# Down products of two expert tiles in one go: channels 0 to 127 on all rows, the last 64 of both tiles on the two halves of the rows

## The chip, the cores and the metric

The kernel runs on one core of one Trainium2 chip. The metric is the device time of one execution in microseconds (us). Everything is in float32. The engines' names in the profile are PE (TensorE, matmuls; PEld is its weight load), DVE (VectorE), ACT (ScalarE), POOL (GpSimd) and SP (SyncE, which only issues DMAs here).

## The reference, cut to what matters

One layer: a gated delta rule attention with 16 heads on 2048 tokens of 512 channels, a layer norm, and then a mixture of experts, of which this case is about:

```python
scores = jnp.einsum('bsd,ed->bse', x, w_gate_router)          # 8 experts
topk_scores, topk_idx = jax.lax.top_k(scores, 2)
topk_probs = jax.nn.softmax(topk_scores, axis=-1)
weights = jnp.sum(topk_probs[..., None] * jax.nn.one_hot(topk_idx, E, dtype=x.dtype), axis=-2)
gate = jnp.einsum('bsd,efd->bsef', x, w_gate_proj)            # f = 192
up = jnp.einsum('bsd,efd->bsef', x, w_up_proj)
hidden = jax.nn.silu(gate) * up
out = jnp.einsum('bsef,edf,bse->bsd', hidden, w_down_proj, weights)
```

The last product is the down product: each token's 192 hidden channels by a 192 x 512 matrix of its expert. After it comes a second layer norm.

## The kernel before

The attention part (lines up to 997) ends with 16 token tiles of 128 tokens in DRAM. `build_moe` then does three things.

**The output projection and the router (lines 1174 to 1197).** For each of the 16 token tiles, PE multiplies 16 heads by `W` (L1146, one matmul a head). DVE adds the input `xin` (L1371), does the layer norm and the router, and counts how many tokens each expert got so far. SP's program meanwhile loads `oT_d` tiles, the expert weights `wgu` and `wd` (one expert for each of the first 8 token tiles), and `xin`, all from one queue, in the order in which they are written.

**The expert tiles (lines 1243 to 1255).** Each token stands in two of 8 expert lists, and the lists are cut into `NET` = 39 tiles of 128 rows, each with one expert. Tile `s` goes through these steps, most of them double buffered by `s % 2`:

- SP loads its row numbers (`idx`, L1114), DVE makes `src` of them (L1472), POOL gathers the rows (`xg`, L1331).
- PE transposes them (`gathered_T`, 4 transposes, L1204), ACT copies the result to `xgT` (L1273).
- PE multiplies by gate and up (`gate_up`, 4 matmuls of 384 columns, L1214). ACT does the silu (L1288), DVE the product `hid` (L1482).
- PE transposes `hid` in two halves of 96 channels (`hid_T`, L1225), and ACT copies them to `hT` (L1279).
- PE does the down product in two matmuls of 96 rows (`down`, L1234); DVE copies the result (L1488), POOL scatters it to DRAM by `idx` (L1338).

The order on PE is written out by hand. An iteration `s` is: first half of `gate_up(s)`, `hid_T(s - 1)`, second half of `gate_up(s)`, `gathered_T(s + 1)`, `down(s - 1)`:

```python
for s in range(NET):
    e = nc.tensor.value_load(tab[0:1, 1, s:s + 1], min_val=0, max_val=E_ - 1)
    gate_up(s, e, range(0, 2))
    if s:
        hid_T(s - 1)
    gate_up(s, e, range(2, KD))
    if s + 1 < NET:
        gathered_T(s + 1)
    if s:
        down(s - 1, before)
    before = e
```

In iteration 0 there is no `down`. `gate_up(s + 1)` waits for ACT's copy of `xgT` (semaphore `c_x`), and on ACT that copy stands behind the silu of tile `s`.

**The end (lines 1293 to 1297 and 1499 to 1512).** Both rows of each token are read back, weighted, added, normed and written.

A float32 matmul is two records of PE in the trace, called passes here, each with a weight load of its own; a transpose is one. The third number pair of a PE row, such as 96*128, is rows by columns of the array in use.

## Time and profile before

| | |
|---|---|
| median of 3 runs | 2241.38 us (2239.17 to 2246.55) |
| the profiled execution: time, span | 2243.25 us, 2241.5 us |
| PE busy | 2097.5 us, 94% of the span |
| mean granted TensorE clock | 0.971 |
| DVE, ACT, POOL busy | 62%, 50%, 24% |
| output projection with router, DMA busy share from 1780 to 1820 us | 0.98 |
| expert tiles, from about 1981 to 2180 us | PE busy 193.4 of the 195 us from 1985 on |

The span runs from the first to the last instruction. The times of a row are from the start of the span. "Busy" adds up the instructions of an engine; a PE row's start to the next row's start is what it really took, since matmuls are pipelined and the shown end of one overlaps the next. The granted clock is a share of 2.4 GHz: 1.00 is full speed and 0.5 is 1.2 GHz.

### The profile page before, as it was taken

The page shows a single profiled execution, that of the slowest core. Times are in us where ns is not written, and L with a number is a line of the kernel's source. Part 1 is how long each engine was busy: PE and PEld are TensorE (multiplying, and loading weights), DVE is VectorE, ACT ScalarE, POOL GpSimd, SP SyncE. Part 2 cuts the span into 40 slices and gives each one's busy share as a digit, 9 for nine tenths or more (in the row PEclk, how much of TensorE's full clock was granted, in tenths as well). Part 3 has the DMA queues.
Part 4 walks back from the last instruction along what each step waited for, and adds up shares of the span by engine and source line. Part 5 has one row for each costly group of instructions (what it writes and reads, how often), then busy time and mean ns, then how long its engine had stood idle before and what let it go on. Part 6 is the DMA issues. An engine that isn't in the chain of part 4 may idle for free. (4 is left out here: it accounts for less than half of the span.)

```text
span 2241.5 us, 46952 instructions
## 1 busy us (share of the span) xinstructions
PE 2097.5 (94%) x17386; PEld 1290.8 (58%) x17386; DVE 1385.5 (62%) x3525; ACT 1117.8 (50%) x3675; POOL 533.4 (24%) x554
## 2 busy tenths in 40 slices
PE   8999999999999999999999999999988999869980
PEld 3566656575666566665657565666655545435540
DVE  3777676777777676867677777777752433322227
ACT  5565657575756566565747575665632000012222
POOL 0022213140312122221304131222213211123332
PEclk9999999999999899999999999999999999979995
DMA  4102031110102030202112010201122984223336
GB/s 176 50 12 62 12 94 69 38 58 11 59 10 80 25 99 11 62 16 53 53 54 95 11 60 9 62 12 59 53 93 75 205 205 114 66 62 109 104 97 223
DMA packets 132131, 157.84 MB, mean 70 GB/s; under 512 B 83761, under 2 KB 89521, under 8 KB 124994
## 3 DMA queue, kind: packets, MB, share of 16 engines
q1 hardware_dynamic: 124642, 134.37, 21.8%
q0 software_dynamic: 7264, 20.47, 2.9%
q8 instruction: 141, 2.31, 0.4%
q14 instruction: 84, 0.69, 0.1%
HBM read 110.87 MB, written 44.00 MB: 69 GB/s over the span
## 5 line engine op out<-in xcount | busy, mean ns | idle before, releaser
L229 PE MATMUL bank<-xb,W 128*128 128x512 f32 x1536 | 740.9, 607 | 8.2 <-DMA W<-in_w_qkvz 8.2
L263 DVE SCALAR_TENSOR_TENSOR acc<-raw,cw,acc 128x512 f32<-128x512 f32 x576 | 449.6, 783 | 68.6 <-ACT acc L252 59.4
L229 PEld LDWEIGHTS bank<-xb,W 128*128 128x128 f32 x1536 | 271.4, 192 | 227.3 <-issue 210.8
L232 PE MATMUL bank<-W,xb 128*128 128x512 f32 x512 | 240.6, 599 | 0.0
L985 POOL TENSOR_TENSOR o<-o,oin 128x512 f32<-128x512 f32 x32 | 44.2, 1382 | 514.7 <-DVE o L952 514.7
L985 POOL TENSOR_TENSOR o<-o,zs 128x512 f32<-128x512 f32 x32 | 43.7, 1365 | 484.2 <-DVE o L952 484.2
L249 ACT COPY hist<-bank 128x3 f32<-128x3 f32 x192 | 31.3, 163 | 240.4 <-PE bank L229 238.4
L232 PEld LDWEIGHTS bank<-W,xb 128*128 128x128 f32 x512 | 92.4, 190 | 96.1 <-issue 94.1
L252 ACT ACTIVATE acc<-bank,cw 128x512 f32<-128x512 f32 x192 | 135.4, 705 | 0.0
L1146 PE MATMUL bank<-W,xb 128*128 128x512 f32 x288 | 132.5, 611 | 0.3 <-PEq L521 0.3
L645 PE MATMUL bank<-qk 128*128 128x256 f32 x512 | 121.2, 380 | 1.1 <-DVE UP L875 0.9
L1214 PE MATMUL bank<-wgu,xb 128*128 x312 | 115.4, 493 | 1.5 <-ACT xb L1273 1.5
L875 DVE SCALAR_TENSOR_TENSOR UP<-bank,ak,UP 128x256 f32<-128x256 f32 x256 | 105.9, 476 | 14.1 <-PE bank L645 14.1
L251 ACT COPY raw<-bank 128x512 f32<-128x512 f32 x192 | 113.7, 592 | 0.0
L806 ACT ACTIVATE qse<-bank,gates 128x128 f32<-128x128 f32 x256 | 72.7, 367 | 79.8 <-PE bank L721 79.8
L645 PEld LDWEIGHTS bank<-qk 128*128 128x128 f32 x512 | 94.6, 190 | 25.8 <-issue 14.1
L217 DVE TENSOR_TENSOR_SCAN gb<-gb,apart 128x128 f32<-128x128 f32 x256 | 98.1, 450 | 0.0
L939 DVE SCALAR_TENSOR_TENSOR r<-bank,gates,vh 128x128 f32<-128x128 f32 x256 | 72.1, 344 | 41.8 <-PE bank L717 41.8
L813 ACT COPY y<-bank 128x512 f32<-128x512 f32 x64 | 37.5, 586 | 118.6 <-PE bank L728 118.6
L973 POOL TENSOR_TENSOR pw<-n2e,powe 128x4 f32<-128x4 f32 x64 | 64.4, 1007 | 132.1 <-DVE n2e L853 130.6
L897 DVE TENSOR_TENSOR tmp<-Zb,Ub 128x1 f32<-128x1 f32 (+14 forms) x240 | 72.3, 301 | 37.0 <-DMA Ub<-ub_d 21.9
L1146 PEld LDWEIGHTS bank<-W,xb 128*128 128x128 f32 x288 | 54.5, 196 | 61.1 <-issue 61.1
(202 smaller groups left out, 3930.5 us busy)
## 6 DMA issues: line engine op xcount, KB each, us to landing
xb<-in_xT SPq DMA_DIRECT2D x16, 1024.0 KB, 6.2
W<-in_w_qkvz SPq DMA_DIRECT2D x16, 1024.0 KB, 5.3
gb<-g_d SPq DMA_DIRECT2D x16, 1024.0 KB, 8.6
oT_d<-oT SPq DMA_DIRECT2D x64, 256.0 KB, 2.4
xb<-oT_d SPq DMA_DIRECT2D x11, 1024.0 KB, 8.3
x_d<-x SPq DMA_DIRECT2D x32, 256.0 KB
W<-y_d SPq DMA_DIRECT2D x32, 256.0 KB, 3.0
wgu<-in_w_gu SPq DMA_DIRECT2D x8, 768.0 KB, 15.7
```

The source lines that it names most:

```text
L217: ins = self.nc.vector.tensor_tensor_scan(line, line, self.apart[:, :], BEFORE, ALU.add, ALU.mult)
L229: mm = self.nc.tensor.matmul(b[:, :], self.W[:, u // HG, k, (u % HG) * P:(u % HG + 1) * P], x[:, k, :], start=k == 0, stop=k == KD - 1)
L232: mm = self.nc.tensor.matmul(b[:, :], x[:, k, u * P:(u + 1) * P], self.W[:, 3, k, :], start=k == 0, stop=k == KD - 1)
L251: self.nc.scalar.copy(rw[:, TAPS - 1:], b[:, :])
L252: self.nc.scalar.activation(ac[:, :], b[:, :], ACT.Copy, scale=self.cw[:, n // NB, u * TAPS + 3:u * TAPS + 4]).then_inc(self.a_p, 1)
L263: self.nc.vector.scalar_tensor_tensor(ac[:, :], rw[:, tap:tap + BT], self.cw[:, n // NB, u * TAPS + tap:u * TAPS + tap + 1], ac[:, :], ALU ...
L645: mm = nc.tensor.matmul(bank[4 + hp][:, (h % 2) * 2 * P:(h % 2 + 1) * 2 * P], kq[:, h, 0, tok], kq[:, h, :, tok], start=True, stop=True)
L806: ins = nc.scalar.activation(qse[:, h, :], bank[3][:, h * P:(h + 1) * P], ACT.Copy, scale=gates[:, s, Q_EG, c * HG + h:c * HG + h + 1])
L875: ins = nc.vector.scalar_tensor_tensor(UP[:, c, h, :, :], bank[4 + hp][:, (h % 2) * 2 * P:(h % 2 + 1) * 2 * P].rearrange("p (u i) -> p u i ...
L985: nc.gpsimd.tensor_tensor(of, of, zs[s % 2][:, c, :], ALU.mult).then_inc(p_u, 1)
L1146: mm = nc.tensor.matmul(bO[i % 4][:, :], oin[i % 3][:, h, :], wo[:, h, :], start=h == 0, stop=h == H - 1)
L1214: mm = nc.tensor.matmul(bGU[s % 2][:, 0:2 * FF], xgT[s % 2][:, k, :], wgu[:, bass.ds(e, 1), k, :].rearrange("p a n -> p (a n)"), start=k = ...
```

## The change

The down product of a tile is split into channels 0 to 127 (one matmul on all 128 rows of the array) and channels 128 to 191 (one matmul on 64 rows). It is done for two tiles together: first both long parts, then both short parts, that of the even tile on rows 0 to 63 and that of the odd tile on rows 64 to 127. Tile 38, the last, has no partner. What goes with it:

- `down(tiles)` is called in iterations 2, 4, ..., 38 for the two tiles before, and once more at the end; iterations with an odd `s` have none.
- `hid_T` transposes channels 0 to 127, and then, for an odd tile, channels 64 to 191 on all 128 columns (so that the last 64 come out on partitions 64 to 127), or, for an even tile, channels 128 to 191 on 64 columns.
- ACT copies the two parts with two instructions (`hT1`, `hT2`).
- The weights: `wd1` holds rows 0 to 127 for all experts (256 KB an expert where `wd` had 384 KB), loaded where `wd` was. Rows 128 to 191 are loaded by SP for each pair of tiles into `wd2` (two loads of 128 KB a pair, `load_w2`), between the loads of `idx`.
- DVE copies `idx` to `to`, which the scatters use, and SP's load of the next `idx` waits for `src` (`w_src`) in place of the scatters. DVE's copies of the results and POOL's scatters go by pairs too, and `source` stands ahead of them.
- The semaphore of `table` is merged with that of `slot`.

```diff
-    wd = sb("wd", [P, E_, 2, D])
+    wd1, wd2 = sb("wd1", [P, E_, D]), [sb(f"wd2{i}", [P, D]) for i in range(2)]
...
-                    sp.dma_start(wd[0:FH, i, :, :], w_dn[:, i, :, :]).then_inc(m_w, 16)
+                    sp.dma_start(wd1[:, i, :], w_dn[i, 0:P, :]).then_inc(m_w, 16)
...
             def load_idx(s):
                 if s >= NIDX:
-                    sp.wait_ge(m_y[(s - NIDX) % NY], ((s - NIDX) // NY + 1) * 16)
+                    sp.wait_ge(w_src, s - NIDX + 1)
...
+            def load_w2(s):
+                if s >= 4:
+                    sp.wait_ge(e_dn, s - 2)
+                for u, t in enumerate((s, min(s + 1, NET - 1))):
+                    e = nc.sync.value_load(tab[0:1, 1, t:t + 1], min_val=0, max_val=E_ - 1)
+                    sp.dma_start(wd2[s // 2 % 2][(low, high)[u], :],
+                                 w_dn[bass.ds(e, 1), P:FF, :].rearrange("a f n -> (a f) n")).then_inc(m_w2[s // 2 % 2], 16)
+
+            AHEAD = NIDX + NXG - 2
+            for s in range(NET + AHEAD):
+                if s < NET:
+                    load_idx(s)
+                if s in (3, 5):
+                    load_w2(s - 3)
+                if s >= 4 + AHEAD and s % 2 == 0:
+                    load_w2(s - AHEAD)
...
-                for j in range(2):
-                    mm = nc.tensor.transpose(bHT[s % 2][0:FH, j * P:(j + 1) * P], hid[s % 2][:, j * FH:(j + 1) * FH],
-                                             ident[:, :])
+                nc.tensor.transpose(bHT[s % 2][:, 0:P], hid[s % 2][:, 0:P], ident[:, :])
+                if s % 2:
+                    mm = nc.tensor.transpose(bHT[1][:, P:2 * P], hid[1][:, HB:FF], ident[:, :])
+                else:
+                    mm = nc.tensor.transpose(bHT[0][low, P:2 * P], hid[0][:, P:FF], ident[:, :])
                 mm.then_inc(e_ht, 1)
 
-            def down(s, e):
-                pe.wait_ge(c_ht, s + 1)
-                if s >= 2:
-                    pe.wait_ge(w_y, s - 1)
-                for j in range(2):
-                    mm = nc.tensor.matmul(bY[s % 2][:, :], hT[s % 2][0:FH, j, :],
-                                          wd[0:FH, bass.ds(e, 1), j, :].rearrange("p a n -> p (a n)"),
-                                          start=j == 0, stop=j == 1)
-                mm.then_inc(e_dn, 1)
+            def down(tiles):
+                pe.wait_ge(c_ht, tiles[-1][0] + 1)
+                if tiles[0][0]:
+                    pe.wait_ge(w_y, tiles[0][0])
+                for s, e in tiles:
+                    nc.tensor.matmul(bY[s % 2][:, :], hT1[s % 2][:, :],
+                                     wd1[:, bass.ds(e, 1), :].rearrange("p a n -> p (a n)"), start=True, stop=False)
+                pe.wait_ge(m_w2[tiles[0][0] // 2 % 2], (tiles[0][0] // 4 + 1) * 32)
+                for s, e in tiles:
+                    nc.tensor.matmul(bY[s % 2][:, :], hT2[(low, high)[s % 2], :], wd2[s // 2 % 2][(low, high)[s % 2], :],
+                                     start=False, stop=True).then_inc(e_dn, 1)
...
-                if s:
-                    down(s - 1, before)
-                before = e
+                if len(done) == 2:
+                    down(done)
+                    done = []
+                done.append((s, e))
             hid_T(NET - 1)
-            down(NET - 1, before)
+            down(done)
...
                 if s >= 2:
-                    act.wait_ge(e_dn, s - 1)
-                nc.scalar.copy(hT[s % 2][0:FH, :, :].rearrange("p j t -> p (j t)"), bHT[s % 2][0:FH, 0:2 * P]).then_inc(c_ht, 1)
+                    act.wait_ge(e_dn, s // 2 * 2)
+                nc.scalar.copy(hT1[s % 2][:, :], bHT[s % 2][:, 0:P])
+                nc.scalar.copy(hT2[(low, high)[s % 2], :], bHT[s % 2][(low, high)[s % 2], P:2 * P]).then_inc(c_ht, 1)
...
+                elif s % 2 == 0 and s:
+                    scatter(s - 2)
+                    scatter(s - 1)
...
+                nc.vector.tensor_copy(to[s % NTO][:, :], idx[s % NIDX][:, :])
```

PE's program before, in the expert tiles from the transposes of gathered rows on to the next tile's gate and up (L1204 is `gathered_T`, L1234 `down`, L1244 the load of the expert's number, L1214 `gate_up`; ISA rows set an address):

```order
L1204 MATMUL bank<-ident,xb 128x128 [waits c_x,m_xg1]
L1204 MATMUL bank<-ident,xb 128x128 x3
L1234 ISA [waits w_y,c_ht]
L1234 MATMUL bank<-wd,hT 128x512
L1234 ISA
L1234 MATMUL bank<-wd,hT 128x512
L1244 TENSOR_LOAD tab
L1244 ISA x2
L1214 ISA [waits w_hid,c_x]
L1214 MATMUL bank<-wgu,xb 128x384
```

Two down matmuls stand between the transposes and the `gate_up` that waits for their copy, in every iteration but the first.

PE's program of the change at the same place, in an iteration with an even `s` (L1223 is `gathered_T`, L1255 the long parts of `down`, L1259 the short ones, L1267 the load of the expert's number):

```order
L1223 MATMUL bank<-ident,xb 128x128 [waits c_x,m_xg1]
L1223 MATMUL bank<-ident,xb 128x128 x3
L1255 ISA [waits w_y,c_ht]
L1255 MATMUL bank<-wd,hT 128x512
L1255 ISA
L1255 MATMUL bank<-wd,hT 128x512
L1259 MATMUL bank<-wd,hT 128x512 [waits m_w21]
L1259 MATMUL bank<-wd,hT 128x512
L1267 TENSOR_LOAD tab
```

Four down matmuls stand there now, two long and two short, with a wait for the short parts' weights.

And in an iteration with an odd `s` (L1233 is `gate_up`, L1243 and L1247 are `hid_T` of an even tile):

```order
L1243 MATMUL bank<-ident,hid 128x128 [waits c_ht,w_hid]
L1247 MATMUL bank<-ident,hid 64x128
L1233 ISA
L1233 MATMUL bank<-wgu,xb 128x384
L1233 ISA
L1233 MATMUL bank<-wgu,xb 128x384
L1223 MATMUL bank<-ident,xb 128x128 [waits c_x,m_xg2]
L1223 MATMUL bank<-ident,xb 128x128 x3
L1267 TENSOR_LOAD tab
L1267 ISA x2
L1233 ISA [waits w_hid,c_x]
L1233 MATMUL bank<-wgu,xb 128x384
```

Nothing but the load of the expert's number is left between the transposes and the `gate_up` that waits for `c_x`.

## Rows read from the trace of the kernel before

**Rows 1.** Busy time by stretch: span part, engines, granted clock, DMA share, GB/s.

```profile
1780.00:1820.00 40.00, 34.52 (x103) 17.66 (x102) 11.79 (x64) 2.36 (x5) 6.37 (x8) 0.95 0.98 193
1985.00:2180.00 195.00, 193.42 (x696) 109.53 (x694) 42.46 (x113) 49.45 (x116) 71.11 (x73) 1.00 0.31 99
```

**Rows 2.** Groups by line on PE, 1975 to 2180 us: busy, mean ns | idle before.

```profile
L1214 PE MATMUL bank<-wgu,xb 128*128 x312 | 115.4, 493 | 1.5 <-ACT xb L1273 1.5
L1234 PE MATMUL bank<-wd,hT 96*128 x156 | 73.5, 594 | 0.5 <-ACT hT L1279 0.5
L1204 PE MATMUL bank<-ident,xb 128*128 128x128 f32 x156 | 23.9, 276 | 17.9 <-DMA xb<-x_d,src 17.9
L1225 PE MATMUL bank<-ident,hid 128*96 128x128 f32 x78 | 14.9, 272 | 0.0
```

**Rows 3.** Timeline of one expert tile: start, length, what [idle before].

```profile
2010.34 0.37 ACT L1279 COPY hT<-bank 96x256 f32<-96x256 f32 x1 [2.65 <-PE bank L1225]
...
2011.43 0.60 PE L1204 MATMUL bank<-ident,xb 128*128 128x128 f32 x4
...
2011.63 0.33 ACT L1288 ACTIVATE sg<-bank 128x192 f32<-128x192 f32 x1 [0.93 <-PE bank L1214]
...
2011.86 1.88 PE L1234 MATMUL bank<-wd,hT 96*128 x4
...
2012.06 0.59 ACT L1273 COPY xb<-bank 128x512 f32<-128x512 f32 x1
...
2013.58 1.46 PE L1214 MATMUL bank<-wgu,xb 128*128 x4
...
2014.88 0.38 PE L1225 MATMUL bank<-ident,hid 128*96 128x128 f32 x2
...
2016.39 0.60 PE L1204 MATMUL bank<-ident,xb 128*128 128x128 f32 x4
```

**Rows 4.** Timeline of iteration 0, the one that has no down product.

```profile
1987.33 0.60 PE L1204 MATMUL bank<-ident,xb 128*128 128x128 f32 x4
...
1987.96 0.58 ACT L1273 COPY xb<-bank 128x512 f32<-128x512 f32 x1
1988.69 1.55 PE L1214 MATMUL bank<-wgu,xb 128*128 x4 [0.77 <-ACT xb L1273]
```

**Rows 5.** Timeline of PE at the gates' projection: four 32-column parts of the array.

```profile
24.80 0.62 PE L349 MATMUL bank<-xb,g_w 128*32 128x512 f32 x2
24.81 0.62 PE L349 MATMUL bank<-g_x,g_w 128*32 128x512 f32 x2
25.25 0.60 PE L349 MATMUL bank<-xb,g_w 128*32 128x512 f32 x2
...
28.37 3.70 PE L232 MATMUL bank<-W,xb 128*128 128x512 f32 x8
```

**Rows 6.** Timeline of PE in the attention part: changes between parts and whole array.

```profile
155.23 1.12 PE L229 MATMUL bank<-xb,W 128*128 128x512 f32 x2
156.28 0.67 PE L695 MATMUL bank<-ZT,UP 64*64 64x64 f32 x8
156.89 1.12 PE L229 MATMUL bank<-xb,W 128*128 128x512 f32 x2
157.94 0.44 PE L676 MATMUL bank<-G,UP 32*32 32x32 f32 x16
158.31 0.68 PE L702 MATMUL bank<-Z,WL 64*64 64x64 f32 x8
```

**Rows 7.** Timeline in the output projection, where PE waits.

```profile
1811.39 0.69 DVE L1371 TENSOR_TENSOR s<-bank,xin 128x512 f32<-128x512 f32 x1 [14.52 <-DMA xin<-in_x_tok]
...
1816.03 0.60 PE L1171 MATMUL bank<-sel,lt 128*128 128x8 f32 x2 [5.49 <-DVE sel L1395]
```

**Rows 8.** Chain that ended last, same stretch: start, length, what.

```profile
1818.00 9.26 PE bank L1146 x16
```

**Rows 9.** DMA issues by line, 1700 to 2241 us: count, KB each, us to landing.

```profile
wd<-in_w_dn SPq DMA_DIRECT2D x8, 384.0 KB, 22.6
```

More of the change, by code:

```diff
@@ L38 @@
 NIDX, NXG, NY = 6, 4, 4
+NTO = 2 * NY
 def wait_for(eng, sem, n):
@@ L1050, in build_moe @@
     src = [sb(f"src{i}", [P, 1], I32) for i in range(NXG)]
+    to = [sb(f"to{i}", [P, 1], I32) for i in range(NTO)]
     nb = [sb(f"nb{i}", [P, 1]) for i in range(NY)]
@@ L1055, in build_moe @@
     hid = [sb(f"hid{i}", [P, FF]) for i in range(2)]
-    hT = [sb(f"hT{i}", [P, 2, P]) for i in range(2)]
+    hT1, hT2 = [sb(f"hT1{i}", [P, P]) for i in range(2)], sb("hT2", [P, P])
     ysb, ya, yb = ([W[:, j, i, :] for i in range(NY)] for j in range(3))
     s2, fin = ([buf[:, i, :] for i in range(NY)] for buf in (xb[0], W[:, 3]))
-    m_c, m_w = sem("m_const"), sem("m_weights")
+    m_c, m_w, m_w2 = sem("m_const"), sem("m_weights"), [sem(f"m_w2{i}") for i in range(2)]
     m_x, m_out = [sem(f"m_x{i}") for i in range(2)], [sem(f"m_out{i}") for i in range(NY)]
@@ L1073, in build_moe @@
     q_r, q_init = sem("q_rstd"), sem("q_init")
+    low, high = slice(0, HB), slice(HB, P)
     bO, bX, bR, bC = (*bank[0:2], *bank[6:8]), bank[2], bank[3], bank[4]
@@ L1112, in load_idx @@
                 if s >= NIDX:
-                    sp.wait_ge(m_y[(s - NIDX) % NY], ((s - NIDX) // NY + 1) * 16)
+                    sp.wait_ge(w_src, s - NIDX + 1)
                 sp.dma_start(idx[s % NIDX][:, :], tok_d[bass.ds(row_of(s), P), :]).then_inc(m_idx[s % NIDX], 16)
-            for s in range(NET):
-                load_idx(s)
+            def load_w2(s):
[13 more added lines that the diff above has]
+                    load_w2(s - AHEAD)
             for u in range(NY):
@@ L1241, in _ @@
             gathered_T(0)
-            before = None
+            done = []
             for s in range(NET):
@@ L1250, in _ @@
                     gathered_T(s + 1)
-                if s:
-                    down(s - 1, before)
-                before = e
+                if len(done) == 2:
+                    down(done)
+                    done = []
+                done.append((s, e))
             hid_T(NET - 1)
-            down(NET - 1, before)
+            down(done)
         @block.scalar
@@ L1335, in _, with scatter @@
                 gather(s)
-            for s in range(NET):
+            def scatter(s):
                 pool.wait_ge(w_y, s + 1)
-                nc.gpsimd.indirect_dma_start(out=y_d, out_offset=rows_of(idx[s % NIDX]), in_=ysb[s % NY],
+                nc.gpsimd.indirect_dma_start(out=y_d, out_offset=rows_of(to[s % NTO]), in_=ysb[s % NY],
                                              in_offset=None).then_inc(m_y[s % NY], 16)
+            for s in range(NET + 1):
                 if s + NXG < NET:
                     gather(s + NXG)
+                if s == NET:
+                    scatter(NET - 1)
+                elif s % 2 == 0 and s:
+                    scatter(s - 2)
+                    scatter(s - 1)
             for i in range(NTT):
@@ L1454, in table @@
+                nc.vector.tensor_reduce(tabf[:, 1, :], past[:, :, :], AX.X, ALU.add).then_inc(w_slot_step, 1)
+                dve.wait_ge(w_slot_step, 8 * NTT + 10)
+                nc.vector.tensor_reduce(tabf[:, 0, :], pastc[:, :, :], AX.X, ALU.add).then_inc(w_slot_step, 1)
+                nc.vector.tensor_scalar(tab[:, 1, :], tabf[:, 1, :], float(E_ - 1), None, ALU.min).then_inc(w_slot_step, 1)
+                dve.wait_ge(w_slot_step, 8 * NTT + 12)
                 nc.vector.scalar_tensor_tensor(tab[:, 0, :], slot_no[:, :], float(P), tabf[:, 0, :], ALU.mult,
@@ L1476, in _, with result @@
                 source(s)
+            def result(s):
+                dve.wait_ge(e_dn, s + 1)
+                if s >= NY:
+                    dve.wait_ge(m_y[s % NY], s // NY * 16)
+                nc.vector.tensor_copy(ysb[s % NY], bY[s % 2][:, :]).then_inc(w_y, 1)
             for s in range(NET + 1):
@@ L1483, in _ @@
                                             ALU.mult).then_inc(w_hid, 1)
-                if s:
-                    dve.wait_ge(e_dn, s)
-                    if s > NY:
-                        dve.wait_ge(m_y[(s - 1) % NY], (s - 1) // NY * 16)
-                    nc.vector.tensor_copy(ysb[(s - 1) % NY], bY[(s - 1) % 2][:, :]).then_inc(w_y, 1)
-                if 1 <= s and s - 1 + NXG < NET:
-                    source(s - 1 + NXG)
+                if s + NXG < NET:
+                    source(s + NXG)
+                if s == NET:
+                    result(NET - 1)
+                elif s % 2 == 0 and s:
+                    result(s - 2)
+                    result(s - 1)
             def shift(i):
@@ L1541 @@
             E_, 2 * FF, KD, P).transpose(3, 0, 2, 1),
-        "w_dn": a(L0_ffn_w_down_proj).transpose(0, 2, 1).reshape(E_, 2, FH, D).transpose(2, 0, 1, 3),
+        "w_dn": a(L0_ffn_w_down_proj).transpose(0, 2, 1),
         "m_le": (j <= i).astype(np.float32),
```

41 lines of the change are left out of this document (19 added, 22 removed).

## The prediction

> **What bounds the kernel now.** I read the stretches first. In the expert tiles PE is busy for 193.4 of 195 us at the full granted clock, DVE for 42, ACT for 49, POOL for 71, and the DMA engines for 0.31 of the time [rows 1]. So PE's own order sets this stage: one tile takes 4.96 us (2011.43 to 2016.39) [rows 3]. In the output projection it is otherwise: from 1780 to 1820 us the DMA engines are busy for 0.98 of the time at 193 GB/s, and PE for 34.5 of 40 us [rows 1]. There DVE waited 14.5 us for `xin`, and PE 5.5 us for DVE [rows 7].
>
> Then the timeline of one tile, where the reader is to see starts, not lengths. The four passes of `down` take 1.72 us (2011.86 to 2013.58), so 0.43 a pass of 512 columns; the four transposes before them 0.43 us (0.11 each) [rows 3]. Under `down` ACT does the silu (2011.63) and the copy of the next tile's `xgT` (2012.06 to 2012.65) [rows 3]. PE's next `gate_up` needs that copy, and finds it done 0.9 us earlier.
>
> The change touches both stages. All of it is summed against the profiled execution, 2243.25 us, which lies 1.9 us above the median of the runs, 2241.38.
>
> **The change part by part.**
>
> *Passes saved.* A pair of tiles had 8 passes of `down`. It now has 4 long ones and 4 short ones, of which two run side by side if the halves of the array do: 6 times 0.43, so 0.86 us less a pair, 16.3 us on 19 pairs. That parts of the array overlap, and how two passes of one matmul stand to that, the gates' projection shows: 32 passes of 512 columns on four column parts (sixteen rows of x2, of which three are shown) go from 24.80 to 28.37 us [rows 5]. That is 3.57 us, or 8 times 0.43 and 0.13 over. Taken in the program's order, where each matmul's second pass stands right behind its first on the same part, they would need 17 slots, 7.3 us. So PE takes the first pass of the next part past the second pass of this one. Row parts show it less purely: 16 passes of 32 columns (about 0.027 us each by 0.43 x 32/512) on two alternating row quarters take 0.37 us, a change of mode included, where 0.43 would be the sum one after another [rows 6]. No row has two row halves that both write all 128 columns. The bounds are 0 (no overlap) and 16.3 us; I take the upper one, since both rows lie by it.
>
> *Changes of mode, for the short parts.* Two passes on the whole array between two stretches of smaller parts take 1.05 us instead of 0.86 (155.23 to 156.28, and again 156.89 to 157.94): 0.19 more. Eight passes of 64 columns between such passes take 0.61 us (156.28 to 156.89) where 8 x 0.43 x 64/512 is 0.43: up to 0.18 more [rows 6]. I read this as 0.09 us at each change, and as much as 0.10 at the second pass behind it, when the weights are 128 columns wide, as they are in the new halves (a quarter of that for 32 columns: 25.25 - 24.80 is 0.45, not 0.43 [rows 5]). Into the halves and out to `gate_up`: 0.09 + 0.10 + 0.09 + 0.10 = 0.38 us a pair (0.30 to 0.40), 7.2 us on 19.
>
> *Changes of mode, for the transposes.* The short transpose of an even tile uses 64 columns of the array, between a transpose and a `gate_up` on 128. By the same prices 0.09 in, 0.09 and 0.10 out: 0.28 us, 5.3 us on 19 tiles. For an odd tile the number and width of the transposes' moving columns stay as they were: nothing. The ends are 0 and 0.38 a tile.
>
> *The iterations without a down product.* This is the largest term. In an odd iteration nothing stands between `gathered_T(s + 1)` and the `gate_up(s + 1)` that waits for ACT's copy. The trace has that case once, iteration 0: the transposes start at 1987.33, the copy runs from 1987.96 to 1988.54, and `gate_up` starts at 1988.69, 1.36 us after the transposes started, with 0.77 us of PE idle put down to ACT [rows 4]. With cover it is 0.43 (2011.43 to 2011.86) [rows 3]. So a `down` taken away there costs 0.93 us beside its own time: 0.77 to 0.93 a tile. Odd `s` from 1 to 37 are 19 iterations: 17.7 us (14.6 at the low end). The even iterations have more cover than before, but nothing waits there for it to be worth anything.
>
> *Side costs that stay covered.* ACT copies `hT` in two pieces instead of one of 0.37 us [rows 3]; two such are 0.7 us at most, and PE needs them only after two gate and up matmuls and the transposes, 2011.86 - 2010.34 = 1.5 us after the copy's start [rows 3]. DVE and POOL do the same copies and scatters by twos, one tile later at most; with DVE at 42 and POOL at 71 of 195 us [rows 1], and four buffers for the rows, the next gather is needed four iterations on. The two loads of 128 KB a pair are issued some four iterations, about 20 us, before their use. `wd`, 384 KB, took 22.6 us to land in the saturated stage [rows 9], but here the engines are busy for 0.31 [rows 1]. If they were late, PE would stand at the short parts with everything behind them.
>
> *The end.* The last tile has no partner: its four passes cost as before, with changes of mode and the second ACT copy on the path: about 0.5 us.
>
> *The output projection.* Five experts' weights stand ahead of the `xin` that DVE waits for: 5 x 128 KB are 0.66 MB less, at 193 GB/s 3.4 us [rows 1]. PE waits 5.5 us there [rows 7], so it can get all of it. The ends are 0 (the transfer is late for another reason than bytes) and 7.9 us: the whole wait, and 2.4 us because the 16 passes behind it take 9.3 us where 16 times 0.43 is 6.9 [rows 8].
>
> *Sum:* -16.3 + 7.2 + 5.3 + 17.7 + 0.5 - 3.4 = +11.0 us. From the median, 2241.4 + 11.0 = 2252.4; the profiled execution would be at 2254.3.
>
> **The rivals.** Within 0.3% (6.7 us) a measurement can't tell this kernel from no change.
>
> *The order of passes is kept (2260.6 us).* If the first pass of the high half waited behind the second of the low one, a pair would need three slots for its short parts, 0.43 us more a pair, 8.2 in all. Against it stand the 3.57 us of the gates' projection [rows 5]. The Trainium skill ("TensorE: Matmul & The Clock Gate", Part 3, The mechanism) says that matmuls start and end in program order, "strict FIFO, no reordering". By that rule the sum would be the one of this rival; the trace disagrees for column parts, and is silent on full-width row halves. Chance 0.11.
>
> *The halves don't overlap at all (2268.7).* The savings of 16.3 us are gone and the mode changes stay. Only the lack of a row with two full-width halves speaks for it. Chance 0.05.
>
> *Transposes on 64 columns take two passes (2256.6).* A transpose is one record now: 78 for 39 tiles with two each [rows 2]. If the narrow form were an ordinary float32 matmul, it would have a second pass of 0.11 us and 0.05 to 0.10 us for its weights, about 4.2 us on 20 tiles. The Trainium skill ("TensorEngine Tiling (Array Packing)", Restrictions under Tile-to-Partition Mapping) lists column tiling as excluding transpose mode for float32. By it this rival's sum would hold. No run here shows it. Chance 0.06.
>
> *A load or a clock goes wrong (2262 and more).* The short weights come late behind SP's two more loads of a table entry each, or the 19 idle pieces lower the granted clock, which was 1.00 through this stage [rows 1]. A half microsecond a pair is 9.5 us. Chance 0.05.
>
> *The other side, no loss: the copy is not waited for (2234.7).* If PE had `xgT` in the odd iterations, 17.7 us fall away and the change just gains. For this ACT would have to be ahead, but its copy needs PE's last transpose, and that stands directly before `gate_up`. It decides the sign: the change breaks even when an odd iteration costs 0.35 us instead of 0.93 (11.0 / 19 = 0.58 less). The fact that iteration 0 runs while PE has just begun is all that speaks for it. Chance 0.06; together with the full 7.9 us of the output projection, it would be faster by more than 0.3%.
>
> **How the numbers follow.** The forecast has 0.67. Its own range, from the bounds of its terms: the wait at 14.6 and the output projection at 7.9 give 2244.8; no gain in the output projection and 0.40 a mode change pair give 2256.2. The kept order (2260.6) and the two-pass transposes lie above; to leave out no more than 2 in 10, the range goes from 2244 to 2262. Slower by over 0.3% is above 2248.1: most of the forecast's range (0.58 of its 0.67), and all four slow rivals, 0.85. Within 0.3%: 0.11, from the forecast's low end (0.09) and a third of the last rival. Faster: 0.04, the rest of that rival.
>
> **What the changed profile would show.** In odd iterations, PE idle of about 0.77 us before the first `gate_up` matmul, put down to ACT's copy, 20 times with iteration 0 (before: 1.5 us in two [rows 2]). The two short matmuls of a pair start some hundredths apart and their two passes take about 1.0 us together with the late second pass; a pair takes 9.92 + 0.73 = 10.65 us. The granted clock stays at 1.00. PE's wait near 1811 us falls from 5.5 to about 2 us. The prediction is wrong if `gate_up` starts 0.43 us after the transposes in odd iterations, if the short halves start 0.43 us apart, or if PE waits at the short parts for `wd2`.

## The result, and the profile after

| | us, median | ratio to the kernel before |
|---|---|---|
| before | 2242.99 (2238.9 to 2254.67, 14 runs) | |
| changed | 2254.39 (2248.08 to 2266.58, 14 runs) | 1.0056, 95% interval 1.0041 to 1.0071 |

The changed kernel is slower by 0.56%, 11.4 us between the medians; the interval goes from about 9 to 16 us. The profiled execution took 2259.67 us, its span 2257.6.

Groups by line on PE in the changed kernel, 1985 to 2250 us: busy, mean ns | idle before. The matmuls of `gate_up` (L1233, the L1214 of before) now stand 16.0 us for ACT's copy of `xgT`, where they stood 1.5 [rows 2]. The short parts (L1259) never wait for their weights.

```profile
L1233 PE MATMUL bank<-wgu,xb 128*128 x312 | 119.0, 505 | 16.0 <-ACT xb L1297 16.0
L1255 PE MATMUL bank<-wd,hT 128*128 x78 | 36.9, 594 | 1.2 <-DVE W L1516 1.2
L1259 PE MATMUL bank<-wd,hT 64*128 64x512 f32 x78 | 22.6, 641 | 0.0
```

Timeline of PE over one pair of tiles, changed kernel: start, length, what, [idle before].

```profile
2009.51 1.55 PE L1233 MATMUL bank<-wgu,xb 128*128 x4 [0.76 <-ACT xb L1297]
...
2011.12 1.46 PE L1233 MATMUL bank<-wgu,xb 128*128 x4
2012.41 0.60 PE L1223 MATMUL bank<-ident,xb 128*128 128x128 f32 x4
2012.85 1.88 PE L1255 MATMUL bank<-wd,hT 128*128 x4
2014.66 1.13 PE L1259 MATMUL bank<-wd,hT 64*128 64x512 f32 x4
2015.72 1.56 PE L1233 MATMUL bank<-wgu,xb 128*128 x4
2017.11 0.27 PE L1243 MATMUL bank<-ident,hid 128*128 128x128 f32 x1
2017.22 0.27 PE L1247 MATMUL bank<-ident,hid 128*64 128x128 f32 x1
2017.33 1.46 PE L1233 MATMUL bank<-wgu,xb 128*128 x4
2018.62 0.60 PE L1223 MATMUL bank<-ident,xb 128*128 128x128 f32 x4
2019.98 1.55 PE L1233 MATMUL bank<-wgu,xb 128*128 x4 [0.76 <-ACT xb L1297]
2021.37 0.27 PE L1243 MATMUL bank<-ident,hid 128*128 128x128 f32 x1
...
2025.13 1.13 PE L1259 MATMUL bank<-wd,hT 64*128 64x512 f32 x4
```

Starts are to be compared, since the lengths overlap. A pair takes 10.47 us (2014.66 to 2025.13), 0.55 more than twice 4.96 [rows 3]. Four readings give that number:

- The four long passes and the four short ones take 1.81 and 1.06 us (2012.85, 2014.66, 2015.72). Four short passes in 1.06 are two slots of 0.43 and 0.20 over: the halves do lie beside each other. Eight passes before took 3.44, so this saves 0.86 for six slots in place of eight.
- The changes of mode: 1.81 is 0.09 more than four slots, 1.06 is 0.20 more than two, and the first two steps of `gate_up` behind them take 1.39 (2015.72 to 2017.11) where they otherwise take 1.29 (2011.12 to 2012.41), 0.10 more. Together 0.39.
- In the odd iteration `gate_up` starts 1.36 us after the transposes (2018.62 to 2019.98) and not 0.43, which is 0.93, and its first two steps take 1.39 in place of 1.29 (2019.98 to 2021.37), 0.10 more. Together 1.02 to 1.03.
- The narrow transpose of the even tile follows its neighbours at 0.11 us (2017.11, 2017.22, 2017.33), like a wide one. It costs nothing.

9.92 - 0.86 + 0.39 + 1.02 = 10.47, where 9.92 is twice 4.96.

At the end, the lone product of tile 38 has a new wait, for DVE's copies of the two results before it (changed kernel, PE):

```profile
2193.36 0.33 PE L1243 MATMUL bank<-ident,hid 128*128 128x128 f32 x1
2193.52 0.27 PE L1247 MATMUL bank<-ident,hid 128*64 128x128 f32 x1
2194.99 1.12 PE L1255 MATMUL bank<-wd,hT 128*128 x2 [1.20 <-DVE W L1516]
```

In the kernel before that product waits 0.54 us, for ACT's copy of `hT`:

```profile
2176.83 0.38 PE L1225 MATMUL bank<-ident,hid 128*96 128x128 f32 x2
2177.75 1.98 PE L1234 MATMUL bank<-wd,hT 96*128 x4 [0.54 <-ACT hT L1279]
```

How long each stage took, from the first and last start of three lines (changed kernel: x16, x156 or x39, shortest/median/longest ns, first to last start us): the sixteen additions of x of the output projection, the first transposes of the expert tiles, and the result copies.

```profile
L1403 DVE TENSOR_TENSOR s<-bank,xin x16: 690/691/693, 1742.5 to 1958.3; 128x512 f32<-128x512 f32 x16
L1223 PE MATMUL bank<-ident,xb x156: 272/273/445, 1987.2 to 2186.6; 128*128 128x128 f32 x156
L1516 DVE COPY W<-bank x39: 680/690/692, 2005.3 to 2197.2; 128x512 f32<-128x512 f32 x39
```

The expert stage, first transpose to last result, is 2197.2 - 1987.2 = 210.0 us. The same rows of the kernel before:

```profile
L1371 DVE TENSOR_TENSOR s<-bank,xin x16: 691/692/693, 1736.6 to 1951.2; 128x512 f32<-128x512 f32 x16
L1204 PE MATMUL bank<-ident,xb x156: 272/273/448, 1981.0 to 2170.5; 128*128 128x128 f32 x156
L1488 DVE COPY W<-bank x39: 691/692/693, 1993.9 to 2179.8; 128x512 f32<-128x512 f32 x39
```

There it is 198.8: the change costs 11.2 us in this stage. The output projection (first to last addition) takes 215.8 against 214.6, and wins nothing. The first addition comes 5.9 us later, behind code that is the same in both. The two pieces left are 2.2 us shorter in the changed kernel together: from the last addition to the first transposes 28.9 against 29.8 us, and from the last result copy to the end of the span 60.4 against 61.7. So 11.2 + 1.2 + 5.9 - 2.2 are the 16.1 us between the two spans.

### The profile page after: what moved, and what is told of

It is laid out like the page before. It is cut to its first block and busy times, and to the rows that moved or that the text cites. A ratio compares the mean times of both kernels' runs of the same rounds, so it can differ in the third digit from the quotient of the medians.

```text
span 2257.6 us, 47213 instructions
## 1 busy us (share of the span) xinstructions
PE 2100.6 (93%) x17386; PEld 1286.1 (57%) x17386; DVE 1385.0 (61%) x3564; ACT 1121.8 (50%) x3714; POOL 534.0 (24%) x554
## 5 line engine op out<-in xcount | busy, mean ns | idle before, releaser
L230 PEld LDWEIGHTS bank<-xb,W 128*128 128x128 f32 x1536 | 271.9, 192 | 227.1 <-issue 210.5
L1233 PE MATMUL bank<-wgu,xb 128*128 x312 | 119.0, 505 | 16.0 <-ACT xb L1297 16.0
```

What stands on the lines that cost most here:

```text
L230: mm = self.nc.tensor.matmul(b[:, :], self.W[:, u // HG, k, (u % HG) * P:(u % HG + 1) * P], x[:, k, :], start=k == 0, stop=k == KD - 1)
L1233: mm = nc.tensor.matmul(bGU[s % 2][:, 0:2 * FF], xgT[s % 2][:, k, :], wgu[:, bass.ds(e, 1), k, :].rearrange("p a n -> p (a n)"), start=k = ...
```

## Experiments

Each run was timed beside the kernel before, in three series: e1 to e4; c_after, e5 and both e6; c_before, e7, e8 and e9. Ratios are best compared within a series. "Pair" is the time between the starts of two successive pairs' down products; "stage" is the expert stage as above; "x adds" is the output projection from the first to the last addition.

| kernel | pair | stage | x adds | ratio to before, 95% interval |
|---|---|---|---|---|
| before, profile used above | 9.92 | 198.8 | 214.6 | |
| changed, first profile | 10.47 | 210.0 | 215.8 | 1.0056 (1.0041 to 1.0071) |
| c_before | 9.92 | 198.4 | 205.9 | 0.9993 (0.9967 to 1.0019) |
| c_after | 10.47 | 210.5 | 205.7 | 1.0032 (1.0013 to 1.0052) |
| e1_cover_order | 9.45 | 190.0 | 205.6 | 0.9945 (0.9923 to 0.9967) |
| e2_long_each | 9.61 | 193.3 | 205.6 | 0.9973 (0.9955 to 0.9992) |
| e3_same_half | 11.33 | 225.8 | 205.6 | 1.0122 (1.0100 to 1.0145) |
| e4_full_rows | 10.94 | 218.0 | 205.0 | 1.0064 (1.0044 to 1.0084) |
| e5_even_wide | 10.48 | 210.5 | 205.8 | 1.0031 (1.0011 to 1.0051) |
| e6_wd1_late | 10.47 | 210.6 | 205.8 | 1.0049 (1.0030 to 1.0069) |
| e6_more_dma | 10.47 | 210.5 | 205.8 | 1.0056 (1.0034 to 1.0078) |
| e7_before_order | 9.92 | 199.2 | 204.9 | 1.0001 (0.9979 to 1.0022) |
| e8_order_bank_wait | 9.44 | 189.2 | 205.1 | 0.9951 (0.9930 to 0.9972) |
| e9_pairs_only | 10.94 | 217.9 | 205.2 | 1.0096 (1.0062 to 1.0131) |

The whole time is the coarser measure. The first addition of x, with nothing but unchanged code ahead of it, starts anywhere from 1729.7 (c_after) to 1748.7 us (e4_full_rows) in these profiles. The difference of the stage to c_before, over 2230 us, gives ratios that lie inside the measured intervals but for three, c_after and e5_even_wide (12.1 us each, 1.0054) and e4_full_rows (19.6 us, 1.0088), which are above by 0.0002 to 0.0004. A part of that is known: the two pieces that lie behind the two stages, as said above, take 28.5 and 60.4 us in c_after and 29.7 and 61.2 in c_before, 2.0 us less. That leaves 10.1 of c_after's 12.1 us, a ratio of 1.0045, inside its interval; the other two come inside it likewise. No run shows whether these 2 us are the change's doing. So the pair and the stage carry the argument, and the ratios say that it comes out in the whole.

### The cover in the odd iterations

**e1_cover_order.** Changed kernel; on PE and on ACT:

```diff
-                gate_up(s, e, range(2, KD))
                 if s + 1 < NET:
                     gathered_T(s + 1)
+                gate_up(s, e, range(2, KD))
...
+                if s + 1 < NET:
+                    x_copied(s + 1)
                 act.wait_ge(e_gu, s + 1)
...
-                if s + 1 < NET:
-                    x_copied(s + 1)
```

> The changed kernel with another order in each iteration: gathered_T(s+1) goes ahead of the last two steps of gate_up(s) on TensorE, and x_copied(s+1) ahead of silu(s) on ScalarE, so that gate_up(s+1) no longer starts right behind the transposes whose copy it needs. Theory (the uncovered copy costs 0.93 to 1.02 us in each of the 19 iterations without down products, 17.7 to 19.4 us): the row of gate_up shows hardly any idle time (16.0 us before), a pair of tiles takes about 9.4 to 9.5 us in place of 10.47, and the time is 17 to 20 us under that of the changed kernel, about 2235 us against 2243 for the kernel before, ratio 0.996 to 0.998. Rival (the pair's extra time lies in the short parts and their changes of mode, and the wait only stands where TensorE would lose time anyway): the time stays within 5 us of the changed kernel's, ratio 1.003 to 1.007. Second rival: a new wait takes its place, of the hidden transposes for the multiplication on VectorE, which now follows on silu 1.5 us before it is needed instead of 2.9; then hid_T shows idle time on DVE.

Timeline of PE in this kernel:

```profile
2011.48 1.13 PE L1259 MATMUL bank<-wd,hT 64*128 64x512 f32 x4
2012.54 1.56 PE L1233 MATMUL bank<-wgu,xb 128*128 x4
...
2014.15 0.60 PE L1223 MATMUL bank<-ident,xb 128*128 128x128 f32 x4
2014.59 2.75 PE L1233 MATMUL bank<-wgu,xb 128*128 x8
2017.17 0.27 PE L1243 MATMUL bank<-ident,hid 128*128 128x128 f32 x1
...
2020.93 1.13 PE L1259 MATMUL bank<-wd,hT 64*128 64x512 f32 x4
```

The last half of one `gate_up` and the first half of the next run as one block of eight passes with no idle time (2014.59 to 2017.17), and the pair takes 9.45 us (2011.48 to 2020.93): 1.02 less, on 19 pairs 19.4. The stage is 20.5 shorter than c_after's: iteration 0 has its copy covered now too, and takes 6.5 us from its first `gate_up` to `hid_T` against 7.4 in c_after (some of which may be the clock there, see below), and the wait at the end is 1.20 us and not 1.37. The gain is larger than was expected: the ratio, 0.9945, lies below the 0.996 to 0.998 forecast, and its interval reaches into that range. `hid_T` shows no wait, so the second rival is out too.

**e2_long_each.** The same products in another order: `down` is split into `long(s, e)`, called in every iteration, and `short(tiles)`.

```diff
+                if s:
+                    long(*done[-1])
                 if len(done) == 2:
-                    down(done)
+                    short(done)
                     done = []
```

> The changed kernel with the long part (channels 0 to 127, two passes, about 0.86 us) of tile s-1 multiplied in every iteration s behind gathered_T(s+1), as the down products of the kernel before were, and only the two short parts kept for every second iteration. The same products, and the same changes of mode. Theory (the cost of the odd iterations is that nothing stands between gathered_T and gate_up): 0.86 of the 0.93 to 1.02 us is covered again, 16 to 17 us in all, the idle time ahead of gate_up falls from 16.0 to under 3 us, and the time is about 2238 us against 2243 for the kernel before, ratio 0.997 to 0.999. Rival (the extra time lies in the products of the pair themselves): the time stays at the changed kernel's, ratio 1.003 to 1.007.

The pair takes 9.61 us, 0.86 less than the changed kernel's, which is what the two passes under the copy are long; the idle time ahead of `gate_up` is gone from the groups, which leave out gaps under 0.15 us. The stage is 17.2 us shorter. Covered time comes back one for one. The copy is still waited for, a little: in the odd iterations `gate_up` starts 1.36 us after the transposes, just as in the changed kernel (2013.67 to 2015.03 in this trace), 0.06 later than the two passes alone would have it, and with the 0.10 behind that this is what the pair has over e1_cover_order's 9.45.

**e9_pairs_only.** Only the pairing, with the 96 and 96 channels, the resident weights and the single `hT` copy of before:

```diff
                 for s, e in tiles:
+                    for j in range(2):
+                        mm = nc.tensor.matmul(bY[s % 2][:, :], hT[s % 2][0:FH, j, :],
+                                              wd[0:FH, bass.ds(e, 1), j, :].rearrange("p a n -> p (a n)"),
+                                              start=j == 0, stop=j == 1)
+                    mm.then_inc(e_dn, 1)
```

> Only the pairing of the change: the down products of two tiles in one go in every second iteration, but each tile's cut into 96 and 96 channels and with weights that stay in SBUF, as in the kernel before. Eight passes a pair, no change of mode, nothing on halves. Theory (the copy without cover costs 1.02 us in each of the 19 odd iterations, and nothing else differs): a pair takes 10.94 us against 9.92, 19.4 us more in all, ratio 1.007 to 1.010 to the kernel before. Rival (a part of the loss comes with the short parts, by the copies of hT in two pieces or by the changes of mode beyond 0.40 a pair): less than 1.02 a pair here.

Timeline of PE in this kernel:

```profile
2009.78 1.55 PE L1229 MATMUL bank<-wgu,xb 128*128 x4 [0.76 <-ACT xb L1290]
...
2013.11 3.60 PE L1250 MATMUL bank<-wd,hT 96*128 x8
...
2024.05 2.31 PE L1250 MATMUL bank<-wd,hT 96*128 x5
```

10.94 us a pair (2013.11 to 2024.05), 1.02 over 9.92, and the stage is 19.5 us longer than c_before's. Pairing by itself loses all that the changed kernel loses and 7.4 us more; the split into 128 and 64 gives a part of it back.

**e7_before_order.** The kernel before with the edit of e1_cover_order.

> The kernel before with the one edit of the first experiment: gathered_T(s+1) ahead of the last two steps of gate_up(s), x_copied(s+1) ahead of silu(s). Theory (the gain of that order is the cover that the changed kernel lacked; the kernel before has cover from down(s-1)): a pair stays at 9.92 us, the time within 3 us of the kernel before, ratio 0.998 to 1.001. Rival (the order is better by itself, whatever the down products do): 5 us or more under the kernel before, and then the 25 us of the first experiment weren't the cover alone.

9.92 us a pair, ratio 1.0001. Where a down product already covers the copy, the order is worth nothing. So what e1_cover_order won was the cover.

### The halves and the changes of mode

**e3_same_half.** Both short parts on the rows of `low`, with a second `hT2` and `wd2[i][low, u, :]`:

```diff
-    nc.tensor.matmul(bY[s % 2][:, :], hT2[(low, high)[s % 2], :], wd2[s // 2 % 2][(low, high)[s % 2], :],
+    nc.tensor.matmul(bY[s % 2][:, :], hT2[s % 2][low, :], wd2[s // 2 % 2][low, s % 2, :],
```

> The changed kernel with the short parts of both tiles on the low half of the rows (a second hT2 and a second place in each wd2; the odd tile's short transpose becomes the even tile's form). The same four passes with 64 rows, the same two changes of mode a pair, but no two products on different halves. Theory (the passes of the two halves lie beside each other, so that four passes take two slots of 0.43 us): the four passes now take four slots, 0.86 us more a pair, 16.3 us in all, a pair takes 11.3 us, and the time is about 2271 us, ratio 1.012 to 1.014. Rival (the halves don't overlap, and what was saved was saved otherwise): the time stays at the changed kernel's, ratio 1.0056.

Timeline of PE:

```profile
2011.61 1.98 PE L1256 MATMUL bank<-wd,hT 64*128 64x512 f32 x4
2013.52 1.56 PE L1233 MATMUL bank<-wgu,xb 128*128 x4
...
2022.94 1.98 PE L1256 MATMUL bank<-wd,hT 64*128 64x512 f32 x4
```

The same four passes now take 1.91 us in place of 1.06, two slots more, and the pair 11.33 (2011.61 to 2022.94), 0.86 more. The overlap is real and worth two whole slots. The first pass of the high half doesn't wait for the second of the low one: that would have needed three slots, 1.49 with the 0.20. The records say the same. In the changed kernel the passes of a pair's short parts start at 2014.66 and 2014.67, then at 2015.19 and 2015.20; here the four start one by one (2011.61, 2012.14, 2012.57, 2013.00). The Trainium skill ("TensorE: Matmul & The Clock Gate", Part 3, The mechanism) states strict program order without reordering. Taken for whole matmuls, this trace doesn't contradict it: both start within 0.01 us, and their second passes too. It would disagree only for the passes, here and at the column parts of [rows 5], if both passes of the first matmul are queued ahead of the second's, and no run shows how they are queued.

**e4_full_rows.** The other half of each `hT2` holds zeros, so that the matmul uses all rows and no mode is changed:

```diff
-    nc.tensor.matmul(bY[s % 2][:, :], hT2[(low, high)[s % 2], :], wd2[s // 2 % 2][(low, high)[s % 2], :],
+    nc.tensor.matmul(bY[s % 2][:, :], hT2[s % 2][:, :], wd2[s // 2 % 2][:, :],
```

> The changed kernel with short parts on all 128 rows: hT2 has a buffer for each tile, whose other 64 rows hold zeros, against both tiles' rows of wd2, so the same result comes out of four whole passes and the mode is never changed. Theory (a change of mode costs about 0.20 us going in and 0.20 us coming back, 0.40 a pair, and the four short passes take two slots): four slots in place of two add 0.86, the two changes fall away for 0.40, so a pair costs 0.46 us more, 8.7 us in all, about 2263 us, ratio 1.008 to 1.011. If the changes of mode cost nothing (rival), it is 16.3 us more, ratio 1.012 to 1.014. If the halves don't overlap (second rival), it is 7.6 us less than the changed kernel, ratio 1.001 to 1.003.

Timeline of PE:

```profile
2019.33 1.88 PE L1255 MATMUL bank<-wd,hT 128*128 x4
2021.05 1.88 PE L1259 MATMUL bank<-wd,hT 128*128 128x512 f32 x4
2022.76 1.46 PE L1233 MATMUL bank<-wgu,xb 128*128 x4
2024.05 0.27 PE L1243 MATMUL bank<-ident,hid 128*128 128x128 f32 x1
```

1.72, 1.71 and 1.29 us: no 0.09, no 0.20, no 0.10 is left. The pair takes 10.94 (2010.11 for the short parts of the pair before, to 2021.05), 0.47 more than the changed kernel's, and 0.86 - 0.47 = 0.39 is the price of the two changes. The stage is 7.5 us longer than c_after's. The ratio, 1.0064, is lower than expected (1.008 to 1.011), with an interval that meets it at the end; by the ratio alone this experiment would have said nothing.

**e5_even_wide.** The even tile's second transpose 128 columns wide (`hid` is 256 wide, the last 64 are zeros):

```diff
-    mm = nc.tensor.transpose(bHT[0][low, P:2 * P], hid[0][:, P:FF], ident[:, :])
+    mm = nc.tensor.transpose(bHT[0][:, P:2 * P], hid[0][:, P:2 * P], ident[:, :])
```

> The changed kernel with the even tiles' second transpose in whole form: 128 columns of hid, the last 64 of them zeros from a buffer that is made wider, in place of 64 columns. The rest is unchanged; the rows that are added are not read. Forecast's price (0.28 us for the change of mode of each 64-column transpose): a pair takes 0.28 us less, 5.3 us in all, ratio 0.002 under the changed kernel's. Theory now (a 64-column transpose follows its neighbours at 0.11 us, as a whole one does): the pair stays at 10.47 us, the time the same within 2 us.

Timeline of PE, at an even tile:

```profile
2010.13 0.27 PE L1243 MATMUL bank<-ident,hid 128*128 128x128 f32 x1
2010.23 0.27 PE L1247 MATMUL bank<-ident,hid 128*128 128x128 f32 x1
2010.35 1.46 PE L1233 MATMUL bank<-wgu,xb 128*128 x4
```

The spacing is that of the narrow form, the stage 210.5 in both. A 64-column transpose between whole ones is free. The Trainium skill ("TensorEngine Tiling (Array Packing)", Restrictions under Tile-to-Partition Mapping) excludes transpose mode in float32 from column tiling. Whether it bears on this transpose isn't shown: it uses 64 columns, in one pass of 0.11 us, as the kernel before's use 96 [rows 2], and the absent price of a change speaks against the array having been put into another mode for it.

### The output projection

**e6_wd1_late** moves the loads of `wd1` from token tiles 0 to 7 to 8 to 15; **e6_more_dma** adds 128 KB to each of tiles 0 to 7 (rows 128 to 191 of the down weights, into a buffer that nothing reads). **c_after** and **c_before** are the two kernels unchanged.

```diff
                 if i < E_:
                     sp.dma_start(wgu[:, i, :, :], w_gu[:, i, :, :]).then_inc(m_w, 16)
                     sp.dma_start(wd1[:, i, :], w_dn[i, 0:P, :]).then_inc(m_w, 16)
+                    sp.dma_start(wdx[low, i, :], w_dn[i, P:FF, :]).then_inc(m_w, 16)
```

> The changed kernel with the eight loads of wd1 (256 KB each) in the last eight of the 16 token tiles of the output projection, in place of the first eight, which also load wgu and x. Forecast's theory (the early stretch is set by the bytes that are moved, 193 GB/s at .98 busy): 5 loads of 256 KB less in it at 193 GB/s are 6.8 us less, ratio 0.003 under the changed kernel's. Rival, which the result of the changed kernel speaks for (128 KB x5 less gave nothing): where the transfers arrive in time anyway, as the missing wait for xin in three of the experiments before shows, the stage is set by TensorE and VectorE, and the time stays within 2 us; the busy share of DMA falls in the early tiles all the same.

> The changed kernel with 128 KB more in each of the first eight token tiles: the rows 128 to 191 of each expert's down weights are loaded once more, into a buffer that nothing reads, so that the early stretch of the output projection moves the bytes of the kernel before. Forecast's theory: 3.4 us more (128 KB x5 at 193 GB/s), up to 7.9; ratio 0.0015 to 0.0035 over the changed kernel's. Rival: within 2 us, with wait of DVE for xin a few us longer where the chip is slow to deliver, and the stage no longer.

> The changed kernel itself, as a control beside the next three, on their chip. Both theories: ratio to the kernel before 1.004 to 1.007. In its profile, the pair of tiles takes 10.47 us and gate_up stands 16 us for the copy on ScalarE. If the first profile of the changed kernel was slow in the output projection only by the chip's transfers of that run, then here the stretch from the first matmul of the output projection to the first of gate_up may be some 243 us, as in the four experiments before, in place of 252.

> The kernel before, as a control with a profile of its own on this chip. Ratio 0.998 to 1.002 by construction. What is asked of its profile is the output projection, from its first to its last matmul: the profile of the kernel before that the prediction used shows 221 us, and the changed kernel there 222; on the chips of the eight experiments so far the same stretch takes 212.0 to 212.4 us whatever its loads were. Theory (the 9 us are the chip's or the run's, not the loads'): the kernel before takes 212 to 213 us here too. Rival (the loads of 384 KB cost it something that the changed kernel saves): 215 us or more.

The additions of x span 205.7 to 205.9 us in all four, with 384, 256 or no KB of down weights a tile in the early stretch. (The expectations speak of PE's first to last matmul there, which is the same stretch with some 6 us more.) The kernel before took 214.6 in the profile that I predicted from, and 205.9 in its control. So the 9 us don't belong to the kernel. They may belong to more than one execution, though: the changed kernel's profile of the first series has them as well (215.8), and the medians of the kernel before are 2242.99 us there and 2231.58, 2234.68 and 2229.91 in the three later series. e6_more_dma shows what more bytes do in a later series. Timeline of DVE in it:

```profile
1794.73 0.69 DVE L1405 TENSOR_TENSOR s<-bank,xin 128x512 f32<-128x512 f32 x1 [7.18 <-DMA xin<-in_x_tok]
1809.48 0.69 DVE L1405 TENSOR_TENSOR s<-bank,xin 128x512 f32<-128x512 f32 x1 [6.46 <-DMA xin<-in_x_tok]
1825.32 0.69 DVE L1405 TENSOR_TENSOR s<-bank,xin 128x512 f32<-128x512 f32 x1 [6.47 <-DMA xin<-in_x_tok]
```

DVE waits 20.1 us for `xin` there, spread over three tiles, and PE is busy for all 40 us from 1792 to 1832. In the three others of its series the same wait is 6.1 us or none. So `xin` does come later, but PE doesn't stand for it. In the two profiles with 9 to 10 us more one wait is 14.5 [rows 7] or 16.9 us long, and behind that PE stands. The changed kernel's first profile (DVE, PE):

```profile
1819.68 0.69 DVE L1403 TENSOR_TENSOR s<-bank,xin 128x512 f32<-128x512 f32 x1 [16.90 <-DMA xin<-in_x_tok]
...
1824.32 0.59 PE L1190 MATMUL bank<-sel,lt 128*128 128x8 f32 x2 [4.80 <-DVE sel L1427]
```

What makes one transfer come 15 us late there and not in the later series I can't say. That 128 KB a tile more doesn't do it by itself is shown by c_before and e6_more_dma; what the bytes are worth where transfers are late, only the first two profiles show (384 KB 214.6 us, 256 KB 215.8).

The whole times are less clean. e6_more_dma's median is 2247.61 us, 5.5 above c_after's 2242.16, and its ratio, 1.0056 against 1.0032, is over it by 0.0024, as the forecast's theory had it (0.0015 to 0.0035); the intervals overlap. Its profile shows nothing of that in the output projection: the first addition comes 12.8 us later than in c_after, behind unchanged code, and both stages are as long. e6_wd1_late, for which that theory had 6.8 us less, is 2.1 us above c_after. And c_after's own ratio, 1.0032, lies below the 1.004 to 1.007 expected.

### The end, and the best version

**e8_order_bank_wait.** e1_cover_order, and a wait for each product's own bank:

```diff
-                if tiles[0][0]:
-                    pe.wait_ge(w_y, tiles[0][0])
                 for s, e in tiles:
+                    if s >= 2:
+                        pe.wait_ge(w_y, s - 1)
```

> The changed kernel in the order of the first experiment, and ahead of each down product a wait for the result copy of its own bank alone (w_y up to s-1) in place of both banks'. In the loop nothing is changed by the second edit (the copies are long done); at the end the single product of tile 38 no longer waits for the copy of tile 37: its wait falls from 1.2 to about 0.5 us. Theory: 0.5 to 0.7 us under the first experiment, which no ratio can tell; a pair 9.45 us, ratio 0.993 to 0.998. Rival: the wait at the end stays (the two copies of hT end last), and the end is as before.

Timeline of PE at the end:

```profile
2154.44 1.12 PE L1255 MATMUL bank<-wd,hT 128*128 x2 [0.60 <-ACT hT L1304]
```

The wait is 0.60 us, now for ACT's copy of `hT`, where it was 1.20; the stage 189.2 against 190.0. This version has the shortest stage, 21 us under the changed kernel's (189.2 against c_after's 210.5): 2219.97 us against 2229.91 for the kernel before, ratio 0.9951. By ratio it can't be told from e1_cover_order (0.9945).

## Why the prediction held, and where its terms were wrong

The prediction had 2252.4 us, slower by 11.0; measured were 2254.39, and 11.4 between the medians. The sign and the mechanism were right: the cover lost in the odd iterations outweighs the passes saved. That the sum came within 0.4 us of the medians is luck. Errors cancelled: the transposes' 5.3 us too much against some 6 too little in four others. And the whole time isn't known that well: the first ratio's interval is about 9 to 16 us, and c_after's 1.0032 is 7.2 us.

- **Passes saved, -16.3.** Right: 0.86 a pair (changed kernel, and e3_same_half, which gives it back to the hundredth).
- **Changes of mode of the short parts, +7.2.** Right: 0.39 a pair against 0.38 (e4_full_rows). It was read from matmuls with 64 and 32 columns at another place, and held at 128.
- **Changes of mode of the transposes, +5.3.** Wrong: 0 (e5_even_wide). I applied the price of a change between matmuls on half the rows and on all to a transpose on fewer columns. Its lower bound, 0, was the value. That a change of columns is always free isn't shown: the gates' projection, on four column parts, has 0.13 us over its eight slots [rows 5].
- **Iterations without a down product, +17.7.** Too small: 1.02 a tile, 19.4 us (e9_pairs_only, e1_cover_order). The row that I used had the rest in it: the first `gate_up` of iteration 0 is 1.55 us long and the others 1.46 [rows 3, 4], so 0.10 came on top of the later start.
- **The end, +0.5.** Too small: 0.9 to 1.1 us. From the transposes of the last `hid` to the last result copy the changed kernel takes 3.8 us (2193.36 to 2197.2) and the one before 2.9 (2176.83 to 2179.8), and in the controls 4.0 and 2.9. Two result copies on DVE stand ahead of the last product, which I hadn't named; e8_order_bank_wait takes 0.6 of the wait away.
- **Output projection, -3.4.** Not seen: 215.8 us against 214.6 in the first profiles, 205.7 against 205.9 in the controls. I took a wait of one profile for a property of the kernel. Its bound of 0 held, and the profiles fit the reason given there, lateness other than by bytes; the whole time of e6_more_dma leaves it in part open. The sign that I named, PE's wait near 1811 us down to about 2 us, failed: 4.8 us in the first profile of the changed kernel, no such wait in the controls of either kernel.

With what was measured: -16.3 + 7.4 + 0 + 19.4 + 0.9 (or 1.1 in the controls) + 0 = +11.4 (or +11.6). The stages differ by 11.2 us in the first profiles and by 12.1 in the controls. What is left over is the very first `gate_up`, in which the granted clock rises from 0.50 to 1.00 behind PE's wait for the first rows: it takes 4.49 us before and 4.36 after, and 4.20 and 4.66 in the controls. The pair was to take 10.65 and took 10.47; the difference is the transposes' 0.28 less the 0.10.

The reading behind the overlap, that PE takes one pass past another, holds for the times; whether it is a reordering is open, as said at e3_same_half. Of the rivals, the kept order of passes and the missing overlap are excluded by 1.06 us for four short passes; two-pass transposes by 0.11; late loads by the short parts' zero idle time; a lower clock in the expert tiles by the passes at 0.43 and the granted clock of 1.00 (last row of this document). The copy that isn't waited for is excluded as the change stood, and it is what e1_cover_order makes true by moving the transposes.

## What to carry over

Before work is taken out from between a producer and its consumer on the engine that sets the time, ask what on another engine it covers: here 0.86 us of passes saved a pair were paid for with 1.02 us of a copy laid bare. The cover need not be the same work: half of another product, moved between the two, gave all of it back and turned 0.3 to 0.6% slower into 0.5% faster. And a wait seen in one profile is a term only when a second profile of the same kernel, from another series of runs, shows it too.

## What I hadn't expected of the hardware

A wait on PE costs more than its length. In the kernel before's profile PE stood 5.49 us [rows 7], and behind that the granted clock was at the lower of its two levels. Busy time by stretch of that kernel:

```profile
1812.00:1816.00 4.00, 0.00 (x0) 0.00 (x0) 3.06 (x17) 0.30 (x1) 0.57 (x1) 0.98 0.83 264
1816.00:1820.00 4.00, 3.97 (x11) 2.78 (x12) 1.65 (x13) 0.58 (x1) 1.25 (x2) 0.50 1.02 336
1820.00:1824.00 4.00, 4.00 (x7) 1.58 (x6) 0.00 (x0) 0.00 (x0) 0.74 (x1) 0.67 0.97 297
1824.00:1828.00 4.00, 4.00 (x17) 2.24 (x16) 0.55 (x1) 0.00 (x0) 0.00 (x0) 1.00 0.86 110
```

The clock is 0.50 (1.2 of 2.4 GHz) from 1816 to 1820, after the wait and not in it, and the sixteen passes there take 9.3 us [rows 8] instead of 6.9. The prediction had these 2.4 us as a bound, without the clock. The 5.5 us of waiting and these 2.4 are 7.9 of the 8.7 us by which this execution's output projection is longer than c_before's. The length of the last wait doesn't decide it alone: in the changed kernel's first profile PE was busy for 2.81 of the 4 us from 1808 to 1812, with one wait of 1.20 us for `oT_d`, and the clock was 0.63 from 1812 to 1816. The 0.76 us waits of the odd iterations left the clock where it was, in the changed kernel:

```profile
2018.00:2022.00 4.00, 3.24 (x15) 1.98 (x14) 0.48 (x3) 1.12 (x3) 1.95 (x2) 1.00 0.64 213
```

And each `gate_up` that starts behind such a wait takes 0.10 us more for its first two steps, as one behind a change of mode does. The 0.76 us of idle time that the profile shows thus stood for 1.02: 0.93 of later start, and 0.10 behind it.
